# Score stacks in seven transfers of one to three parts, the first batch's parts on VectorE, a head's columns apart

## The chip, the cores and the metric

One core of a Trainium2 chip runs the whole program. The metric is the device time of one execution in microseconds (us), lower is better. TensorE (PE) does the matmuls, VectorE (DVE), ScalarE (ACT) and GpSimd (POOL) the elementwise work, and SyncE (SP) issues every DMA, in program order, on one queue.

## The reference, cut to what matters

Sixteen graphs of 512 nodes with 128 features go through four attention layers, each followed by a residual sum and a layer norm. The change touches the first layer only (eight heads of 16 columns), and the last layer norm.

```python
normed = layer_norm(x, gamma1, beta1)
qkv = normed.reshape(b_, n_, H, HD).transpose(0, 2, 1, 3)
scores = jnp.einsum('bhqd,bhkd->bhqk', qkv, qkv) * scale
masked = jnp.where(adj_matrix[:, None, :, :] > 0, scores, -jnp.inf)
attn = jax.nn.softmax(masked, axis=-1)
out = jnp.einsum('bhqk,bhkd->bhqd', attn, qkv)
...                                   # residual, second layer norm, MLP; three more attention layers
x = _layernorm(x + _L3_gnn_ref(...), axis=-1)     # ln_out in the kernel
```

The first layer's scores are wanted to float32 precision from bf16 matmuls. The kernel splits the normalized input q into three bf16 parts, h, m and l (high, middle, low), and a score is the sum of six products of parts: hh, hm, mh, mm, hl, lh. The six are one matmul with 96 contracted rows: the left stack `stL` holds six blocks of 16 rows (one block is one part of a head's 16 columns), the right stack `stR` the six partners.

## The kernel before, in words

Every engine walks one list of times, `course()`: each piece of work has an offset (in `SCORES`, `WEIGHTS`, `WHEN_SP`, `WHEN_POOL`, `WHEN_DVE` and so on) from the start of its batch, batches start 14 units apart, and on each engine the pieces stand in the program in the order of start plus offset. So about five batches are in flight, the order on each engine is fixed, and only semaphores decide when a piece runs. A piece that waits holds up all that stands behind it on its engine.

For batch b the part of the work that the change touches runs so:

- DVE: `ln1.stats` (L320, L323), the mean and variance of the input.
- POOL: `ln1.roots` (L330, L334), then `scale_here` (L348): four instructions of 128x128 that write `qn`; `q_affine` (L571, L575): times gamma, plus beta, into the value tile `VA`; `q_part` 0 to 2 (L564, L566, L588): three casts to bf16 into `QP` and two subtractions that leave the rest in `qn`.
- SP: `turn_parts` (L432): four transposing DMAs of `QP` into `qT`; `keep_parts` (L439): `qT` to `parts_dram` in device memory, one DMA; `stack` (L449): twelve DMAs, one for each 16-row block of `stL` and `stR`, 128 KB each. Behind `stack(0)` stand the loads of the constants, then the second batch's adjacency, the turning of the mask (L456), the second batch's `turn_parts`, and `max_rows` (L466), which writes the rows of maxima into `stR`.
- PE: `score` (L1066) waits for all stack loads of its batch before its first matmul. Later `weights` (L1093, L1094) computes the same scores again with the maxima and the mask added in; it waits for `max_rows`.
- DVE: `top` (L856) takes the maximum of each score tile as it comes out of PE. POOL splits the maxima (L597 to L603), PE turns them (L1157), ACT copies them to `mT` (L741), SP's `max_rows` moves them.

On DVE the first batch's mask (`make_bias0`, L882) and the presets (memsets, L823 to L833) stand between the first batch's statistics and the second batch's.

The end of a batch is `ln_out`: statistics on DVE, roots on POOL, `scale_here` (L348) on POOL into `xo`, `store` on SP (L484). For the last batch that is the end of the program, beside a flag that DVE computes (L979, L982).

Before the change a row of `parts_dram` is head times 16 plus column. One block of a stack therefore takes, for each of its 16 rows, eight pieces of 1 KB that lie 16 KB apart.

Of the kernel before, what the change touches and what calls it, by code (L numbers as in the profile page):

```python
# [13 lines left out]
P = 128  # L14
# [7 lines left out]
BIG = -9e15  # L22
TERMS_L = "hhhmml"
TERMS_R = "hmlhmh"
K0 = len(TERMS_L) * D0
KM = K0 + 3
STACK_LOADS = 2 * len(TERMS_L)
LSTACK_LOADS = 6
# [181 lines left out]
def adj_resnorm_kernel(nc, x, adj, gamma1, beta1, gamma2, beta2, W1, b1, W2, b2, Wl1, WTl1, bl1, al1,  # L210
                       a2s, a3s, out):
    ctx = ExitStack()
    with ctx:  # L213
# [89 lines left out]
        class Norm:  # L303


            def __init__(self, name, roots=4):
# [7 lines left out]
                self.done = steps(name + "_done", NT)  # L314

# [29 lines left out]
            def scale_here(self, pool, b, src, dst):  # L345
                pool.wait_ge(self.root.sem, self.root.upto(b, 2))  # L346
                for t in range(NT):
                    pool.tensor_scalar(dst[:, t, :], src[:, t, :], self.mv[:, t, 0:1], self.rs[:, t:t + 1],  # L348
                                       ALU.subtract, ALU.mult).then_inc(self.done.sem, 1)

        ln2, lnf, ln_x2, ln_x3 = (Norm(name) for name in ("ln2", "lnf", "ln_x2", "ln_x3"))
        ln1, ln_out, ln_g = (Norm(name, roots=2) for name in ("ln1", "ln_out", "ln_g"))

# [20 lines left out]
        def heads(m):  # L374
            return m.rearrange("p t (h d) -> p t h d", h=H0)

        def rows_of(t):
# [24 lines left out]
        def ring(use, b):  # L402
            return T[T_RANK[use, b] % RING_T]

        @block.sync
        def _(sp):
# [34 lines left out]
            def stack(b):  # L441
                sp.wait_ge(s_part, 16 * (b + 1))
                if b >= 2:
                    sp.wait_ge(s_score, scored("A", H0 - 1, b - 2))
                    sp.wait_ge(s_weigh, weighted("A", H0 - 1, b - 2))
                part = parts_dram[b % 2].rearrange("s (h d) n -> s d h n", d=D0)
                for st, terms in ((stL, TERMS_L), (stR, TERMS_R)):
                    for k, s in enumerate(terms):
                        sp.dma_start(st[b % 2][D0 * k:D0 * (k + 1), :, :], part["hml".index(s)]).then_inc(s_stack, 16)  # L449

# [31 lines left out]
            def store(b):  # L482
                sp.wait_ge(ln_out.done.sem, ln_out.done.upto(b, NT))
                sp.dma_start(tiles(out, b), xo[:, :, :]).then_inc(s_out, 16)  # L484
# [66 lines left out]
        def _(pool):  # L551
# [9 lines left out]

            def round_off(v, b, k, part, left, src):
                pool.wait_ge(v.sem, v.upto(b, k - 1))
                pool.tensor_copy(part, src).then_inc(v.sem, 1)  # L564
                pool.wait_ge(v.sem, v.upto(b, k))
                pool.tensor_tensor(left, src, part, ALU.subtract).then_inc(v.sem, 1)  # L566

            def q_affine(b):
                pool.wait_ge(s_qload, 16 * 2)
                pool.wait_ge(ln1.done.sem, ln1.done.upto(b, NT))  # L570
                pool.tensor_tensor(qn[:, :, :], qn[:, :, :], rows_of(g1b), ALU.mult).then_inc(q_v.sem, 1)  # L571
                pool.wait_ge(q_v.sem, q_v.upto(b, 1))
                if b >= 3:
                    pool.wait_ge(s_value, valued("A", H0 - 1, b - 3))
                pool.tensor_tensor(VA[b % 3][:, :, :, 0:D0], heads(qn[:, :, :]), heads(rows_of(be1b)),  # L575
                                   ALU.add).then_inc(q_v.sem, 1)

            def q_part(b, k):
                part = QP[:, :, k, :]
                if k == 0:  # L580
                    if b:
                        pool.wait_ge(s_qturn, 16 * NT * b)
                    round_off(q_v, b, 3, heads(part), heads(qn[:, :, :]), VA[b % 3][:, :, :, 0:D0])
                if k == 1:
                    round_off(q_v, b, 5, part, qn[:, :, :], qn[:, :, :])
                if k == 2:
                    pool.wait_ge(q_v.sem, q_v.upto(b, 6))
                    pool.tensor_copy(part, qn[:, :, :]).then_inc(q_v.sem, 1)  # L588

            def split(b, g):  # L590
# [36 lines left out]
            def l_parts(b):  # L627
                pool.wait_ge(s_xact, by_act("lsd", b))
                if b:
                    pool.wait_ge(s_lstack, 16 * LSTACK_LOADS * b)  # L630
                pool.tensor_copy(lpart["h"][:, :], lsd[:, :]).then_inc(lp_v.sem, 1)
                pool.wait_ge(lp_v.sem, lp_v.upto(b, 1))
                pool.tensor_tensor(lsd[:, :], lsd[:, :], lpart["h"][:, :], ALU.subtract).then_inc(lp_v.sem, 1)
                round_off(lp_v, b, 3, lpart["m"][:, :], lsd[:, :], lsd[:, :])
                pool.wait_ge(lp_v.sem, lp_v.upto(b, 4))
                pool.tensor_copy(lpart["l"][:, :], lsd[:, :]).then_inc(lp_v.sem, 1)

            for at in course():
# [15 lines left out]
                if (b := on(at, WHEN_POOL["out_roots"])) is not None:  # L654
                    ln_out.roots(pool, b)
                    if b:
# [8 lines left out]
                if (b := on(at, WHEN_POOL["ln1_roots"])) is not None:  # L665
                    ln1.roots(pool, b)
                    if b:
                        pool.wait_ge(q_v.sem, q_v.upto(b, 0))
                    ln1.scale_here(pool, b, xin[b % 3], qn)
                if (b := on(at, WHEN_POOL["q_affine"])) is not None:  # L670
                    q_affine(b)
                for k in range(3):
                    if (b := on(at, WHEN_POOL[f"q_part{k}"])) is not None:
                        q_part(b, k)

# [145 lines left out]
        def _(dve):  # L821
# [101 lines left out]
            def attend(k, xprev, b):  # L923
# [3 lines left out]
                if before:  # L927
                    norm = ln_x3 if OC_TURN[before - 1][0] == "C" else ln_out
                    dve.wait_ge(norm.done.sem, norm.done.upto(OC_TURN[before - 1][1], NT))
                dve.wait_ge(oc_r[k].sem, oc_r[k].upto(b, 1))  # L930
# [9 lines left out]
            for at in course():  # L940
# [345 lines left out]
```

## Time and profile before

| what | us |
|---|---|
| median of three runs | 1351.73 |
| lowest, highest | 1350.11, 1352.77 |
| the profiled execution, its own time | 1350.57 |
| its span | 1348.8 |
| busy in the span: PE, ACT, DVE, POOL | 1232.8, 1049.3, 1039.0, 634.9 |

The rows are one execution, taken by the hardware profiler. A row of the timeline gives the start, the duration, the engine (SPq is SP's queue), the line, the operation, the tiles written and read, the count, and in brackets how long the engine had been idle before and what ended that. [...] The share of DMA is the mean over 16 DMA engines.

### The profile page before, as it was taken

The numbers are of one execution on the slowest core, as the hardware profiler recorded it, in microseconds if no ns is written. First come the engines' busy times: TensorE is split into PE (matmuls) and PEld (weight loads), VectorE is DVE, ScalarE is ACT, GpSimd is POOL, SyncE is SP. The second block draws the span as 40 slices with busy tenths as digits, with TensorE's granted clock in tenths as the row PEclk, the third lists the DMA queues.
The fourth block names the chain that finished last, engine by engine and source line by source line (L and its number), as shares of the span: only waits on it lengthen the run. The fifth ranks groups of instructions, "written<-read, shape, count | busy, mean of one in ns | idle before, by whom it ended". The sixth has DMA issues, their size and how long they took to land. (4 is left out here: it accounts for less than half of the span.)

```text
span 1348.8 us, 27408 instructions
## 1 busy us (share of the span) xinstructions
PE 1232.8 (91%) x8884; PEld 734.8 (54%) x8974; DVE 1039.0 (77%) x2977; ACT 1049.3 (78%) x2257; POOL 634.9 (47%) x858
## 2 busy tenths in 40 slices
PE   0687999999999999999999999999999999998864
PEld 0123355666565565666565665656665655656543
DVE  5555879888888978888888978898888888575832
ACT  1145698979797988979797989979797979887842
POOL 4235263646554564645564554736465325242221
PEclk9988999999999999999999999999999999989986
DMA  4756252415352332605253523525152511010000
GB/s 100 136 93 133 69 103 56 97 29 107 69 107 69 87 77 65 111 23 99 67 107 69 106 61 81 90 60 109 21 107 68 99 27 41 10 48 2 17 17 9
DMA packets 145745, 95.83 MB, mean 71 GB/s; under 512 B 72128, under 2 KB 129088, under 8 KB 145600
## 3 DMA queue, kind: packets, MB, share of 16 engines
q1 hardware_dynamic: 145600, 94.03, 33.2%
q8 instruction: 74, 1.21, 0.4%
q14 instruction: 71, 0.58, 0.2%
HBM read 63.84 MB, written 14.68 MB: 58 GB/s over the span
## 5 line engine op out<-in xcount | busy, mean ns | idle before, releaser
L856 DVE CUSTOM_DVE_ANT_0 spill<-S,bias 128x512 bf16<-128x512 f32 x512 | 335.2, 685 | 105.1 <-PE S L1066 104.2
L721 ACT ACTIVATE PT<-T 128x512 f32<-128x512 f32 x512 | 281.1, 597 | 107.9 <-PE T L1094 56.0
L866 DVE CUSTOM_DVE_ANT_0 Y<-S,bias 128x512 f32<-128x512 f32 x384 | 254.5, 686 | 86.0 <-PE S L1066 68.8
L701 ACT ACTIVATE Y<-Y 128x512 f32<-128x512 f32 x384 | 275.1, 723 | 12.6 <-DVE Y L874 12.4
L723 ACT ACTIVATE PT<-T 128x512 f32<-128x512 f32 x384 | 207.2, 596 | 49.6 <-PE T L1105 47.7
L1066 PE MATMUL S<-stR,stL 96*128 96x512 bf16 x512 | 189.5, 399 | 52.4 <-DMA stR<-query_parts 50.8
L874 DVE SCALAR_TENSOR_TENSOR Y<-Y 128x2052 f32<-128x2052 f32 x96 | 222.4, 2316 | 2.4
L1105 PE MATMUL T<-identf,Y 128*128 128x128 f32 x1536 | 207.1, 279 | 11.7 <-ACT Y L701 7.4
L1105 PEld LDWEIGHTS T<-identf,Y 128*128 128x128 f32 x1536 | 177.7, 143 | 58.9 <-issue 30.4
L1093 PE MATMUL T<-stR,stL 99*128 99x512 bf16 x512 | 197.1, 385 | 8.7 <-issue 5.0
L1094 PE MATMUL T<-mask,identh 128*128 128x512 bf16 x422 | 162.0, 384 | 0.0
L1120 PE MATMUL OA<-PT,VA 128*32 128x512 f32 x1024 | 144.6, 603 | 0.0
L1142 PEld LDWEIGHTS OR<-x,PT 128*128 128x128 f32 x1024 | 127.2, 193 | 14.2 <-issue 7.2
L1066 PE MATMUL S<-xT,xaT 128*128 128x512 f32 x256 | 129.9, 617 | 3.2 <-ACT xT L741 3.2
L1142 PE MATMUL OR<-x,PT 128*128 128x128 f32 x1024 | 129.2, 278 | 0.7
L1066 PEld LDWEIGHTS S<-stR,stL 96*128 96x128 bf16 x512 | 49.1, 99 | 141.3 <-issue 90.7
L1093 PEld LDWEIGHTS T<-stR,stL 99*128 99x128 bf16 x512 | 50.3, 98 | 84.6 <-ACT PT L721 29.8
L1066 PE MATMUL S<-st1R,st1L 96*128 96x512 bf16 x256 | 87.3, 383 | 8.1 <-DVE Y L866 5.0
L597 POOL CAST MP<-mxA 128x16 bf16<-128x16 f32 x32 | 34.2, 1069 | 111.3 <-DVE mxA L856 111.3
L330 POOL TENSOR_SCALAR ln_out_ve<-ln_out_mv 128x4 f32<-128x4 f32 x16 | 3.7, 232 | 172.2 <-DVE ln_out_mv L323 172.2
L1094 PEld LDWEIGHTS T<-mask,identh 128*128 128x128 bf16 x512 | 50.7, 99 | 52.8 <-issue 7.1
L348 POOL TENSOR_SCALAR xo<-OC,ln_out_mv,ln_out_rs 128x128 f32<-128x128 f32 x64 | 76.2, 1202 | 3.1 <-POOL ln_out_rs L334 3.0
(130 smaller groups left out, 1894.3 us busy)
## 6 DMA issues: line engine op xcount, KB each, us to landing
adji<-in_adj SPq DMA_DIRECT2D x16, 1024.0 KB, 5.8
adjj<-in_adj SPq DMA_DIRECT2D x16, 1024.0 KB, 6.1
stL<-query_parts SPq DMA_DIRECT2D x96, 128.0 KB, 4.7
stR<-query_parts SPq DMA_DIRECT2D x96, 128.0 KB, 6.9
query_parts<-qT SPq DMA_DIRECT2D x16, 384.0 KB, 3.1
xin<-in_x SPq DMA_DIRECT2D x16, 256.0 KB, 3.5
layer_result<-x SPq DMA_DIRECT2D x16, 256.0 KB, 6.1
out<-xo SPq DMA_DIRECT2D x16, 256.0 KB, 6.4
```

Source lines behind the costliest of these rows:

```text
L701: act.activation(y, y, ACT.Exp, bias=Y[n % 2][:, i, N:N + 1], scale=-1.0, accum_out=total).then_inc(s_exp, 1)
L721: act.activation(dst, src, ACT.Exp, scale=D0 ** -0.5).then_inc(s_weighed, 1)
L723: act.activation(dst, src, ACT.Copy).then_inc(s_weighed, 1)
L856: dve.tensor_tensor_reduce(out=spill[:, n % NT, :], in0=src, in1=bias0[b % 2][:, i, :], scale=1.0, scalar=-3e38, op0=ALU.add, op1=ALU.max, ...
L866: dve.tensor_tensor_reduce(out=Y[r % 2][:, i, 0:N], in0=src, in1=bias1[b % 2][:, rows, :], scale=-1.0, scalar=3e38, op0=ALU.add, op1=ALU.m ...
L874: dve.scalar_tensor_tensor(out=Y[p][:, :, :], in0=Y[p][:, :, :], scalar=0.2, in1=Y[p][:, :, :], op0=ALU.mult, op1=ALU.min).then_inc(s_leak, 1)
L1066: pe.matmul(S[n % RING_S][:, :], lhsT, rhs, start=True, stop=True).then_inc(s_score, 1)
L1093: pe.matmul(dst[:, :], stL[b % 2][:, h, P * j:P * (j + 1)], stR[b % 2][:, h, :], start=True, stop=False)
L1094: pe.matmul(dst[:, :], identh[:, :], mask0[b % 2][:, j, :], start=False, stop=True).then_inc(s_weigh, 1)
L1105: ins = pe.transpose(dst[:, P * j:P * (j + 1)], Y[r % 2][:, i, P * j:P * (j + 1)], identf[:, :])
L1120: ins = pe.matmul(OA[W0 * h:W0 * (h + 1), :], VA[b % 3][:, j, GROUP * g + h, :], PT[n % 2][:, h, :], start=(j == 0), stop=(j == NT - 1))
L1142: ins = pe.matmul(OR[:, D * i:D * (i + 1)], PT[n % 2][:, i, P * j:P * (j + 1)], (x2 if kind == "C" else x3)[:, j, :], start=(j == 0), stop ...
```

## The change

The rows of `parts_dram` become column times eight plus head (`by_column`), so that a block's 16 rows of eight heads are one run in memory, 8 KB for each row of the stack, and several parts in a row are one run as well. The six products are put in another order, in which `stL` is h, then h m, then h m l, and `stR` is m, then h m l, then h, then h: seven transfers of 16, 32, 48, 16, 48, 16 and 16 rows. The bytes are the same, 768 KB for each stack. To lay the columns so, the casts of `q_part` write, and the subtractions read, `QP` with a step of eight bf16 elements (16 bytes) from one column of a head to the next.

`scale_here` becomes two instructions of 128x512 with broadcast operands, a subtraction and a multiplication, in place of four of 128x128. `round_off`, `q_affine` and `q_part` take the engine as an argument: for the first batch they, and `ln1`'s `scale_here`, run on DVE right behind the statistics, ahead of the mask and the presets; for the others they stay on POOL. The last batch's `ln_out.scale_here` runs on DVE behind its statistics, ahead of the flag.

```diff
-TERMS_L = "hhhmml"
-TERMS_R = "hmlhmh"
-K0 = len(TERMS_L) * D0
+TERMS_L = ("h", "hm", "hml")
+TERMS_R = ("m", "hml", "h", "h")
+TERMS = sum(map(len, TERMS_L))
+K0 = TERMS * D0
...
-STACK_LOADS = 2 * len(TERMS_L)
+STACK_LOADS = len(TERMS_L) + len(TERMS_R)
...
             def scale_here(self, pool, b, src, dst):
                 pool.wait_ge(self.root.sem, self.root.upto(b, 2))
-                for t in range(NT):
-                    pool.tensor_scalar(dst[:, t, :], src[:, t, :], self.mv[:, t, 0:1], self.rs[:, t:t + 1],
-                                       ALU.subtract, ALU.mult).then_inc(self.done.sem, 1)
+                over_row = [P, NT, D]
+                pool.tensor_tensor(dst[:, :, :], src[:, :, :], self.mv[:, :, 0:1].broadcast_to(over_row),
+                                   ALU.subtract).then_inc(self.done.sem, 1)
+                pool.wait_ge(self.done.sem, self.done.upto(b, 1))
+                pool.tensor_tensor(dst[:, :, :], dst[:, :, :], self.rs[:, :].rearrange("p (t a) -> p t a", a=1).broadcast_to(over_row),
+                                   ALU.mult).then_inc(self.done.sem, 1)
...
+        def by_column(m):
+
+            return m.rearrange("p t (d h) -> p t h d", h=H0)
...
+        def q_part(eng, b, k):
+            part, rest = by_column(QP[:, :, k, :]), heads(qn[:, :, :])
+            if k == 0:
+                if b:
+                    eng.wait_ge(s_qturn, 16 * NT * b)
+                round_off(eng, q_v, b, 3, part, rest, VA[b % 3][:, :, :, 0:D0])
+            if k == 1:
+                round_off(eng, q_v, b, 5, part, rest, rest)
+            if k == 2:
+                eng.wait_ge(q_v.sem, q_v.upto(b, 6))
+                eng.tensor_copy(part, rest).then_inc(q_v.sem, 1)
...
-                part = parts_dram[b % 2].rearrange("s (h d) n -> s d h n", d=D0)
-                for st, terms in ((stL, TERMS_L), (stR, TERMS_R)):
-                    for k, s in enumerate(terms):
-                        sp.dma_start(st[b % 2][D0 * k:D0 * (k + 1), :, :], part["hml".index(s)]).then_inc(s_stack, 16)
+                for st, runs in ((stL, TERMS_L), (stR, TERMS_R)):
+                    k = 0
+                    for run in runs:
+                        first = "hml".index(run[0])
+                        part = parts_dram[b % 2][first:first + len(run)].rearrange("s (d h) n -> (s d) h n", h=H0)
+                        sp.dma_start(st[b % 2][k:k + D0 * len(run), :, :], part).then_inc(s_stack, 16)
+                        k += D0 * len(run)
...
                 if (b := on(at, WHEN_POOL["out_roots"])) is not None:
                     ln_out.roots(pool, b)
-                    if b:
-                        pool.wait_ge(s_out, 16 * b)
-                    ln_out.scale_here(pool, b, OC, xo)
+                    if b < B - 1:
+                        if b:
+                            pool.wait_ge(s_out, 16 * b)
+                        ln_out.scale_here(pool, b, OC, xo)
...
                     ln_out.stats(dve, b, OC)
+                    if b == B - 1:
+                        dve.wait_ge(s_out, 16 * b)
+                        ln_out.scale_here(dve, b, OC, xo)
...
                     ln1.stats(dve, b, xin[b % 3])
+                    if b == 0:
+                        ln1.scale_here(dve, b, xin[b % 3], qn)
+                        q_affine(dve, b)
+                        for k in range(3):
+                            q_part(dve, b, k)
```

## Rows read from the trace of the kernel before

**Rows 1.** Windows: start:end, us, busy PE, PEld, DVE, ACT, POOL, PEclk, DMA, GB/s.

```profile
64.00:77.40 13.40, 8.16 (x46) 3.42 (x46) 5.63 (x24) 5.94 (x9) 3.94 (x9) 0.93 0.93 127
240.00:1200.00 960.00, 954.35 (x7103) 580.60 (x7176) 803.75 (x2313) 836.68 (x1810) 491.34 (x649) 1.00 0.35 74
```

**Rows 2.** Waits, whole span: the waiter, its releaser, total us, times, longest.

```profile
PE S L1066 <- DMA stR<-query_parts: 50.8, 5, 40.8
```

**Rows 3.** Timeline of PE: first weights, first scores of batches 1 and 2.

```profile
62.20 0.58 PE L1093 MATMUL T<-stR,stL 99*128 99x512 bf16 x1 [4.82 <-issue]
...
77.40 1.44 PE L1066 MATMUL S<-stR,stL 96*128 96x512 bf16 x3 [4.92 <-DMA stR<-query_parts]
...
126.09 0.88 PE L1066 MATMUL S<-stR,stL 96*128 96x512 bf16 x3 [4.52 <-DMA stR<-query_parts]
```

**Rows 4.** Timeline of all engines, the start of the program.

```profile
6.41 3.13 POOL L348 TENSOR_SCALAR qn<-xin,ln_mv,ln_rs 128x128 f32<-128x128 f32 x4
...
10.30 1.72 DVE L882 TENSOR_SCALAR bias<-adji 128x2048 bf16<-128x2048 int32 x1 [5.55 <-DMA adji<-in_adj]
...
17.02 0.61 POOL L588 CAST QP<-qn 128x512 bf16<-128x512 f32 x1
...
26.88 2.70 SPq L449 DMA_DIRECT2D stL<-query_parts  x6
...
28.93 0.80 DVE L320 BATCH_NORM_STATS2 ln_st<-xin 128x6 f32<-128x128 f32 x4
29.62 2.79 SPq L449 DMA_DIRECT2D stR<-query_parts  x6
...
41.44 0.69 DVE L856 CUSTOM_DVE_ANT_0 spill<-S,bias 128x512 bf16<-128x512 f32 x1 [11.44 <-PE S L1066]
41.44 0.61 POOL L588 CAST QP<-qn 128x512 bf16<-128x512 f32 x1
...
53.88 5.11 SPq L432 DMA_TRANSPOSE qT<-QP  x4
...
55.25 0.27 ACT L741 ACTIVATE mT<-T 48x128 bf16<-48x128 bf16 x1 [41.08 <-PE T L1157]
...
59.03 1.89 SPq L466 DMA_DIRECT2D stR<-mT  x3
```

**Rows 5.** Groups by shape (DVE, POOL): busy us, mean ns; idle before.

```profile
L915 DVE TENSOR_TENSOR cB<-T,rdB 128x512 f32<-128x512 f32 x16 | 11.1, 692 | 1.6
L842 DVE TENSOR_SCALAR w1s<-w1s,g2c 128x512 f32<-128x512 f32 x1 | 0.5, 466 | 0.0
L571 POOL TENSOR_TENSOR qn<-qn,g1b 128x512 f32<-128x512 f32 x16 | 20.4, 1274 | 0.8 <-POOL qn L348 0.5
```

**Rows 6.** DMA view, 2 to 11 us in 40 slices: the first adjacency's load.

```profile
GB/s 118 180 298 323 255 98 32 43 23 14 11 20 39 30 20 27 30 64 134 157 200 316 344 405 400 419 400 410 382 346 319 219 146 64 36 0 0 0 0 0
```

**Rows 7.** PE alone by stretch behind the second wait: busy, clock, DMA share, GB/s.

```profile
77.40:82.30 4.90, 4.90 (x12) 0.50 0.04 7
82.30:88.00 5.70, 5.70 (x34) 1.00 0.78 222
```

**Rows 8.** Timeline behind the third wait: the MLP's layer norm.

```profile
125.26 0.20 POOL L337 TENSOR_TENSOR lnf_shift<-lnf_minus,lnf_rs 128x4 f32<-128x4 f32 x1
...
127.46 1.64 ACT L342 ACTIVATE x<-sumx,lnf_shift,lnf_rs 128x128 f32<-128x128 f32 x4
...
129.98 1.06 PE L1151 MATMUL T<-identf,x 128*128 128x128 f32 x4
```

**Rows 9.** Timeline of POOL, the end of the program.

```profile
1342.04 3.13 POOL L348 TENSOR_SCALAR xo<-OC,ln_out_mv,ln_out_rs 128x128 f32<-128x128 f32 x4 [0.18 <-POOL ln_out_rs L334]
```

**Rows 10.** Timeline of a batch in steady flow: POOL's parts, its roots, PE.

```profile
642.10 1.16 POOL L566 TENSOR_TENSOR qn<-VA,QP 128x512 f32<-128x512 f32 x1
643.70 0.23 POOL L330 TENSOR_SCALAR ln_x_ve<-ln_x_mv 128x4 f32<-128x4 f32 x1 [0.45 <-DVE ln_x_mv L323]
...
649.52 0.60 PE L1151 MATMUL T<-identf,x 128*128 128x128 f32 x4
```

More of the change, by code:

```diff
@@ L303, in adj_resnorm_kernel, with __init__ @@
         class Norm:
-            def __init__(self, name, roots=4):
+            def __init__(self, name, roots=4, passes=NT):
                 self.st, self.mv = sb(name + "_st", [P, NT, 6]), sb(name + "_mv", [P, NT, 2])
@@ L313, in __init__ @@
                 self.root = steps(name + "_root", roots)
-                self.done = steps(name + "_done", NT)
+                self.passes, self.done = passes, steps(name + "_done", passes)
             def stats(self, dve, b, src):
@@ L346, in scale_here @@
                 pool.wait_ge(self.root.sem, self.root.upto(b, 2))
-                for t in range(NT):
-                    pool.tensor_scalar(dst[:, t, :], src[:, t, :], self.mv[:, t, 0:1], self.rs[:, t:t + 1],
-                                       ALU.subtract, ALU.mult).then_inc(self.done.sem, 1)
+                over_row = [P, NT, D]
[4 more added lines that the diff above has]
+                                   ALU.mult).then_inc(self.done.sem, 1)
         ln2, lnf, ln_x2, ln_x3 = (Norm(name) for name in ("ln2", "lnf", "ln_x2", "ln_x3"))
-        ln1, ln_out, ln_g = (Norm(name, roots=2) for name in ("ln1", "ln_out", "ln_g"))
+        ln1, ln_out = (Norm(name, roots=2, passes=2) for name in ("ln1", "ln_out"))
+        ln_g = Norm("ln_g", roots=2)
         ctx.enter_context(nc.allow_non_contiguous_dma(reason="columns of a few hundred constants, once"))
@@ L403, in ring, with round_off, q_affine @@
             return T[T_RANK[use, b] % RING_T]
+        def round_off(eng, v, b, k, part, left, src):
+            eng.wait_ge(v.sem, v.upto(b, k - 1))
+            eng.tensor_copy(part, src).then_inc(v.sem, 1)
+            eng.wait_ge(v.sem, v.upto(b, k))
+            eng.tensor_tensor(left, src, part, ALU.subtract).then_inc(v.sem, 1)
+        def q_affine(eng, b):
+            eng.wait_ge(s_qload, 16 * 2)
+            eng.wait_ge(ln1.done.sem, ln1.done.upto(b, 2))
+            eng.tensor_tensor(qn[:, :, :], qn[:, :, :], rows_of(g1b), ALU.mult).then_inc(q_v.sem, 1)
+            eng.wait_ge(q_v.sem, q_v.upto(b, 1))
+            if b >= 3:
+                eng.wait_ge(s_value, valued("A", H0 - 1, b - 3))
+            eng.tensor_tensor(VA[b % 3][:, :, :, 0:D0], heads(qn[:, :, :]), heads(rows_of(be1b)),
+                               ALU.add).then_inc(q_v.sem, 1)
+        def q_part(eng, b, k):
[9 more added lines that the diff above has]
+                eng.tensor_copy(part, rest).then_inc(q_v.sem, 1)
         @block.sync
@@ L482, in store @@
             def store(b):
-                sp.wait_ge(ln_out.done.sem, ln_out.done.upto(b, NT))
+                sp.wait_ge(ln_out.done.sem, ln_out.done.upto(b, 2))
                 sp.dma_start(tiles(out, b), xo[:, :, :]).then_inc(s_out, 16)
@@ L560, in _ @@
             pool.wait_ge(s_const, 6)
[L562 to L580, printed above, removed]
-                    if b:
[L582 to L588, printed above, removed]
             def split(b, g):
@@ L633, in l_parts @@
                 pool.tensor_tensor(lsd[:, :], lsd[:, :], lpart["h"][:, :], ALU.subtract).then_inc(lp_v.sem, 1)
-                round_off(lp_v, b, 3, lpart["m"][:, :], lsd[:, :], lsd[:, :])
+                round_off(pool, lp_v, b, 3, lpart["m"][:, :], lsd[:, :], lsd[:, :])
                 pool.wait_ge(lp_v.sem, lp_v.upto(b, 4))
@@ L655, in _ @@
                     ln_out.roots(pool, b)
-                    if b:
-                        pool.wait_ge(s_out, 16 * b)
-                    ln_out.scale_here(pool, b, OC, xo)
+                    if b < B - 1:
+                        if b:
+                            pool.wait_ge(s_out, 16 * b)
+                        ln_out.scale_here(pool, b, OC, xo)
                 if (b := on(at, WHEN_POOL["add_up"])) is not None:
@@ L668, in _ @@
                         pool.wait_ge(q_v.sem, q_v.upto(b, 0))
-                    ln1.scale_here(pool, b, xin[b % 3], qn)
-                if (b := on(at, WHEN_POOL["q_affine"])) is not None:
-                    q_affine(b)
+                        ln1.scale_here(pool, b, xin[b % 3], qn)
+                if b := on(at, WHEN_POOL["q_affine"]):
+                    q_affine(pool, b)
                 for k in range(3):
-                    if (b := on(at, WHEN_POOL[f"q_part{k}"])) is not None:
-                        q_part(b, k)
+                    if b := on(at, WHEN_POOL[f"q_part{k}"]):
+                        q_part(pool, b, k)
             def general_pool(b):
@@ L928, in attend @@
                     norm = ln_x3 if OC_TURN[before - 1][0] == "C" else ln_out
-                    dve.wait_ge(norm.done.sem, norm.done.upto(OC_TURN[before - 1][1], NT))
+                    dve.wait_ge(norm.done.sem, norm.done.upto(OC_TURN[before - 1][1], norm.passes))
                 dve.wait_ge(oc_r[k].sem, oc_r[k].upto(b, 1))
```

## The prediction, made before the changed kernel was run

> **What bounds the kernel now.** I read the busy times by stretch first. In steady flow PE is busy 954.35 us of 960 at full clock, with ACT next at 836.68 [rows 1]: PE is the bound, and the change gives it neither less nor more to do, since a stack keeps its 96 rows and all matmuls stay. A gain can come only from the stretches in which PE has nothing to do: the start, the filling of the pipeline and the end. The waits come second: PE waits 50.8 us for stack loads, five times, 40.8 us of it at the start [rows 2]. The timeline of PE shows the two other long ones, 4.92 us ahead of batch 1's first scores and 4.52 us ahead of batch 2's [rows 3]; the last two come to 0.6 us together. Third, the timeline of the start shows what comes before the first score: POOL makes the first batch's parts from 6.41 to 17.63 us, SP turns and keeps them, and its twelve stack issues run from 26.88 to 32.41 [rows 4]. The last byte lands at 40.8. Behind its stack issues SP goes on without a pause to the rows of maxima at 59.03 [rows 4], on whose landing PE's first weights start at 62.20 [rows 3].
>
> The program's own time is 1350.57, 1.8 over its span, and 1.2 under the median of the runs. The sum is made against 1350.57, and the prediction is then put on the median.
>
> **Parts on VectorE (first batch).** POOL's chain of 11.2 us [rows 4] goes. DVE does nine instructions instead: six with two operands (two scalings, two affine, two subtractions) at 0.69, the row of a 128x512 product, and three casts, for which no row exists; the nearest is a 128x512 instruction with one operand, 0.47 [rows 5]. With eight handoffs of 0.08, estimated from the gaps of POOL's own chain, that is 4.15 + 1.4 + 0.6 = 6.2, done at 12.6: 5.0 us earlier. Dearer casts (0.69) cost 0.7. The mask waited for its data until 10.30 [rows 4] and would now start at 12.6. So the presets and batch 1's statistics, 28.93 before [rows 4], come 2.3 us later, and the statistics, 1.1 us long, end at 32.3. That is covered as long as the first score tile isn't there before: it came to DVE at 41.44 [rows 4].
>
> **Seven transfers.** An issue costs 0.46 us (12 in 5.5 us [rows 4]) whatever it moves, so five fewer free SP 2.3 us earlier. With the 5.0 above, all behind the stack on SP comes 7.3 us earlier: the turning of batch 1's parts (53.88 before) at 46.6, the rows of maxima at 51.7. Neither finds its data late. POOL's parts of batch 1, done at 42.05 before [rows 4], are done near 43.9 (2.3 late by DVE's statistics, less 0.5 for the new scaling). The maxima, in `mT` at 55.52 [rows 4], come as much earlier as DVE's first tile. For that the landing counts. A stack took 13.4 to 13.9 us from its first issue to PE's start (26.88 to 40.8; 64.0 to 77.4). While the second stack moves, the DMA engines are 0.93 busy at only 127 GB/s [rows 1], but with the 1 MB adjacency, in 2 KB rows on 128 partitions, they reached 400 to 419 [rows 6]. At that rate 1.57 MB take 3.9 us, plus some 2.5 from issue to first landing: 6.4. The range is thus 6.4 to 13.4. I take 9, nearer to the fast end, since pieces grow from 1 KB to 8 KB, but each transfer still reaches only 16 to 48 partitions. The first stack then lands at 21.9 + 9 = 30.9, DVE is free at 32.3, and the tile that came at 41.44 comes 9.1 earlier, the maxima at 46.4, ahead of SP's 51.7. So SP sets PE's first weights: **7.3 us earlier**.
>
> [...]
>
> **Second wait (batch 1).** PE would have come at 72.48; all is 7.3 earlier, the stack's issue too, and the landing after 9 instead of 13.4 us leaves a wait of 0.5 in place of 4.92. Next late is DVE, which reads each tile for 0.69 [rows 4] and has batch 2's statistics at this place in its program; I take off half a tile for it. **4.0 us**.
>
> **Third wait (batch 2).** 4.8 us sooner landed would remove all 4.52. But the MLP's layer norm is next late: POOL's shift was ready at 125.46, ACT needs 1.64, PE transposed that result at 129.98 [rows 8]. Without the wait PE would come to it at 129.98 - 4.52 = 125.5, but the result is there at 125.46 + 1.64 = 127.1 at best: a gain of at most 2.8. ACT, which started at 127.46, gains 2.0. I take **2.3 us**.
>
> **Clock.** Behind the second wait PE's granted clock is 0.50, the lower of its levels, until 82.3, then 1.00 [rows 7]; it was idle for 4.92 us before. After the third it is the same. At 1.00 those 12 matmuls would take some 2.4 us less, were they not paced in part by DVE. I take 0.5 a wait, from 0 to 1.2: **1.0 us** for both.
>
> **The end.** POOL's last scaling, 3.13 us [rows 9], becomes two DVE instructions at 0.69 and a handoff: **1.6 us**. The flag on DVE comes about 3 us later than now, still ahead of the landing of the output.
>
> **POOL in later batches.** Scaling becomes two instructions of 1.27 [rows 5] in place of four that take 3.13 [rows 9], 0.5 us less for each norm. PE bounds, so nothing is counted. The steps of 16 bytes in `QP` have no row. Nearest are the same instructions with unit steps, so I take no extra; the other end stands among the rivals.
>
> Sum: 7.3 + 4.0 + 2.3 + 1.0 + 1.6 = 16.2, hence 1334.4 against 1350.57, and with the 1.2 to the median about **1335**.
>
> **Rivals.** (a) *The transfers stay slow* (13.4 us), because narrow targets and not the pieces limit them. Their full share at 127 GB/s allows it; the adjacency speaks against only in part, as its target is wide. The first tile comes at 21.9 + 13.4 + 0.6 = 35.9, 5.5 earlier, and the maxima still ahead of SP: 7.3 stays. Both later waits and the clock stay. 7.3 + 1.6 = 8.9: 1343.
>
> (b) *Strided parts are slow.* Three casts and two subtractions for which the step is 16 bytes run at half speed on DVE: 3 x 0.47 + 2 x 0.69 = 2.8 us more, a gain of 13.4: 1338. [...] No row of this trace shows it.
>
> (c) *Slower: the same steps on POOL, in every batch.* In steady flow the cast and the subtraction of the first part stand directly ahead of the x2 norm's roots, before which POOL idles 0.45 us [rows 10]. The roots take about 1.8, ACT's scaling 1.64 as in [rows 8], and PE transposes at 649.52 [rows 10]: 649.52 - 643.70 - 1.8 - 1.64 leaves 2.3 to spare. If the two (0.61 + 1.16 [rows 4, 10]) took over 2.7 us longer, 2.5 times their time, PE would wait. From 3.2 times on (3.9 us longer, a wait of 1.2 in each of 14 batches) it costs more than all gains; at four times it is 5.3 - 2.7 = 2.6 us in 14 batches: 1335 + 36 = 1371. Against it: the first cast reads from `VA` with a gap behind every 16 columns, the third from the unbroken `qn`, and the third's 0.61 [rows 4] is what the trace shows for the first too; but neither writes with a step.
>
> (d) *The change doesn't bite*: a contiguous source spreads over few DMA engines. From 17 us for a stack on, the later waits grow by more than the start and the end gain. At 60% of today's rate it takes 22: the first tile comes at 44.5, the weights 0.4 earlier than now, and each later wait is 8.6 longer: 17.2 - 0.4 - 1.6 = 15 slower, 1367.
>
> **Chances.** Forecast 0.63, with a range of its own of 1329 to 1340 (DMA at 6.4 us and no clock loss at one end, half of the later waits left at the other); (a) 0.17, (b) 0.12, (c) 0.05, (d) 0.03. The range from 1329 to 1344 takes in (a) and (b). About 0.2% (2.7 us) is what runs of this kernel can tell from no change: faster 0.92, same 0.03, slower 0.05.
>
> **What would show it.** Right: nine DVE instructions from 6.4 to about 12.6; stack issues from about 21.9, seven of them; PE's first score near 31; first weights near 55; no DMA wait over 1 us ahead of batches 1 and 2, and a new one ahead of the x1 transposes; steady busy time as before. Wrong: a landing over 12 us after the first issue, casts over 1 us, PE under 99% in steady flow. The prediction fails most easily where a chain that I call covered (batch 1's parts, the presets) is not.

## The result and the profile after

The changed kernel takes 1361.04 us (median; 1358.77 to 1362.5) against 1350.11 for the kernel before on the same chip: a ratio of 1.0076, with an interval from 1.0058 to 1.0093. It is 0.76% slower, where 1335 us and a gain were forecast. The profiled execution has a span of 1357.8 us, against 1348.8.

Windows of the changed kernel (columns as in [rows 1]; PEclk is the granted clock of PE as a share of its full one): the first batch's second norm, and steady flow.

```profile
160.00:240.00 80.00, 74.46 (x552) 42.74 (x559) 62.38 (x184) 63.90 (x138) 43.60 (x52) 0.96 0.31 80
240.00:1200.00 960.00, 949.82 (x7030) 572.94 (x7104) 802.53 (x2293) 826.60 (x1787) 540.12 (x601) 1.00 0.32 74
```

The steady row answers the second of [rows 1]. PE lost 4.5 us of busy time in 960, and POOL is 49 us busier. The prediction had both stay as they were.

Waits of the changed kernel: the waiter, its releaser, total us, times, longest.

```profile
PE S L1088 <- DMA stR<-query_parts: 40.6, 3, 36.1
PE T L1173 <- ACT x L344: 21.6, 16, 6.4
PE T L1179 <- POOL MP L616: 4.8, 1, 4.8
```

The first row answers [rows 2]: the waits for stacks did shrink, from 50.8 to 40.6 us. The second one was 13.2 us in five waits before; eleven new ones have come. The third, for the parts of the maxima, is new in its size (1.1 us before).

Groups by shape on POOL, batches 1 to 15: busy us, mean ns; idle before.

```profile
L417 POOL CAST QP<-VA 128x512 bf16<-128x512 f32 x15 | 37.5, 2497 | 0.4
L441 POOL CAST QP<-qn 128x512 bf16<-128x512 f32 x15 | 37.2, 2482 | 0.1
L419 POOL TENSOR_TENSOR qn<-VA,QP 128x512 f32<-128x512 f32 x15 | 23.5, 1566 | 1.2
```

The cast that takes 0.61 us in [rows 4] takes 2.49, 4.1 times as long, and the subtraction of [rows 10] 1.57 in place of 1.16.

Timeline of the start of the changed kernel, which answers [rows 3] and [rows 4].

```profile
9.29 1.30 DVE L417 CAST QP<-VA 128x512 bf16<-128x512 f32 x1
...
14.16 1.30 DVE L441 CAST QP<-qn 128x512 bf16<-128x512 f32 x1
...
24.70 1.27 SPq L489 DMA_DIRECT2D stL<-query_parts  x3
26.02 1.81 SPq L489 DMA_DIRECT2D stR<-query_parts  x4
...
49.35 2.45 POOL L441 CAST QP<-qn 128x512 bf16<-128x512 f32 x1
51.39 1.54 POOL L610 CAST MP<-mxA 128x16 bf16<-128x16 f32 x1
...
51.83 5.07 SPq L470 DMA_TRANSPOSE qT<-QP  x4
53.84 0.30 PE L1179 MATMUL T<-identh,MP 128*48 128x128 bf16 x1 [4.78 <-POOL MP L616]
...
60.12 0.58 PE L1115 MATMUL T<-stR,stL 99*128 99x512 bf16 x1 [4.04 <-issue]
...
73.31 0.81 PE L1088 MATMUL S<-stR,stL 96*128 96x512 bf16 x3 [2.49 <-DMA stR<-query_parts]
...
120.80 0.81 PE L1088 MATMUL S<-stR,stL 96*128 96x512 bf16 x3 [2.05 <-DMA stR<-query_parts]
```

DVE ends the first parts at 15.5 (17.63 before). POOL ends those of batch 1 at 51.8, where it ended them at 42.05 before. Two things queue behind that: the parts of the maxima on POOL itself, for which PE waits 4.78 us, and the turning on SP, which starts at 51.83. PE's first weights come 2.1 us earlier than in [rows 3]. The waits of 4.92 and 4.52 us there are 2.49 and 2.05.

Timeline of a batch in steady flow, which answers [rows 10].

```profile
646.35 2.50 POOL L417 CAST QP<-VA 128x512 bf16<-128x512 f32 x1
648.92 1.57 POOL L419 TENSOR_TENSOR qn<-VA,QP 128x512 f32<-128x512 f32 x1
650.28 1.30 DVE L903 TENSOR_SCALAR bias<-adjj 128x2048 bf16<-128x2048 int32 x1
650.58 1.09 POOL L332 TENSOR_SCALAR ln_x_ve<-ln_x_mv 128x4 f32<-128x4 f32 x1
...
653.38 1.65 ACT L344 ACTIVATE x<-cB,ln_x_shift,ln_x_rs 128x128 f32<-128x128 f32 x4 [1.43 <-POOL ln_x_shift L339]
655.08 0.66 PE L1173 MATMUL T<-identf,x 128*128 128x128 f32 x4 [0.46 <-ACT x L344]
```

POOL has no idle time left ahead of the roots. ACT waits 1.43 us for the shift and PE 0.46 us for ACT.

**The ledger.** SP issues the rows of maxima twice in each batch, always behind the same work, so the start of each such issue, compared between two kernels, tells how far one is ahead. For the changed kernel against the one before:

```
stretch                                    change here   ahead by then
start to first rows (56.95, before 59.03)     -2.08          2.08
second wait            (17.73 for 20.44 us)   -2.71          4.79
behind it              (24.15 for 22.18)      +1.97          2.82
third wait             (23.33 for 25.94)      -2.61          5.43
next two               (64.83 for 64.02)      +0.81          4.62
first batch's x2 norm  (42.32 for 36.67)      +5.65         -1.03
steady flow, batch after batch, about +0.92   +9.5         -10.50
tail                                          -1.5          -9.0
```

The last entry is the difference of the spans, 1348.8 - 1357.8.

The +0.81 of the next two stretches is the rest of two things that nearly cancel. Behind the third wait PE is back at its full clock sooner (a mean of 0.81 in place of 0.67 up to the same matmuls), which gives 1.0 us from the ledger's cut on (1.2 from PE's start; below, under the clock). Then it waits 1.8 us longer for the stack `st1R`, whose parts (`lph`, `lpm`, `lpl`) POOL makes from `lsd` in between its casts of `q_part`. The first row is the kernel before, the second the changed one:

```profile
148.58 0.59 PE L1066 MATMUL S<-st1R,st1L 96*128 96x512 bf16 x2 [1.18 <-DMA st1R<-lpl]
...
143.95 0.59 PE L1088 MATMUL S<-st1R,st1L 96*128 96x512 bf16 x2 [3.00 <-DMA st1R<-lpl]
```

In the runs below this wait is 1.2 us where the casts are short (elements in a row, old layout) and 2.8 us with the layout alone, so it is another price of the steps.

### The profile page after: what moved, and what is told of

Its sections match the earlier page's. It is cut to its first block and busy times, and to the rows that moved or that the text cites. A ratio compares the mean times of both kernels' runs of the same rounds, so it can differ in the third digit from the quotient of the medians.

```text
span 1357.8 us, 27264 instructions
## 1 busy us (share of the span) xinstructions
PE 1237.8 (91%) x8884; PEld 734.2 (54%) x8974; DVE 1057.8 (78%) x2988; ACT 1048.6 (77%) x2257; POOL 690.4 (51%) x783
## 5 line engine op out<-in xcount | busy, mean ns | idle before, releaser
L715 ACT ACTIVATE Y<-Y 128x512 f32<-128x512 f32 x384 | 275.0, 723 | 12.8 <-DVE Y L888 12.6
L888 DVE SCALAR_TENSOR_TENSOR Y<-Y 128x2052 f32<-128x2052 f32 x96 | 228.4, 2380 | 2.4
L1088 PE MATMUL S<-stR,stL 96*128 96x512 bf16 x512 | 189.5, 399 | 42.4 <-DMA stR<-query_parts 40.6
L1164 PEld LDWEIGHTS OR<-x,PT 128*128 128x128 f32 x1024 | 127.2, 193 | 14.2 <-issue 7.2
L1088 PEld LDWEIGHTS S<-stR,stL 96*128 96x128 bf16 x512 | 49.1, 99 | 130.4 <-issue 78.9
L610 POOL CAST MP<-mxA 128x16 bf16<-128x16 f32 x32 | 60.9, 1904 | 90.3 <-DVE mxA L870 90.3
L332 POOL TENSOR_SCALAR ln_x_ve<-ln_x_mv 128x4 f32<-128x4 f32 x32 | 19.5, 609 | 154.6 <-DVE ln_x_mv L325 153.6
L625 POOL TENSOR_TENSOR cB<-cB,x 128x512 f32<-128x512 f32 x16 | 20.4, 1273 | 118.3 <-DVE cB L929 118.3
```

The source lines that it names most:

```text
L715: act.activation(y, y, ACT.Exp, bias=Y[n % 2][:, i, N:N + 1], scale=-1.0, accum_out=total).then_inc(s_exp, 1)
L888: dve.scalar_tensor_tensor(out=Y[p][:, :, :], in0=Y[p][:, :, :], scalar=0.2, in1=Y[p][:, :, :], op0=ALU.mult, op1=ALU.min).then_inc(s_leak, 1)
L1088: pe.matmul(S[n % RING_S][:, :], lhsT, rhs, start=True, stop=True).then_inc(s_score, 1)
L1164: ins = pe.matmul(OR[:, D * i:D * (i + 1)], PT[n % 2][:, i, P * j:P * (j + 1)], (x2 if kind == "C" else x3)[:, j, :], start=(j == 0), stop ...
```

## The experiments

In all of them a ratio is that to the kernel before on the same chip. A figure of the ledger is from here on the start of SP's issue less its start in the kernel before, so minus is ahead. The expectations name three theories on the loss with letters. S: the steps of 16 bytes make POOL late. T: the scaling in two instructions costs it. D: the larger transfers disturb others. Two more are on why a stack lands no sooner: N, the set of partitions that a transfer writes limits it, one transfer behind another; P, its pieces or the number of engines do.

**Elements in a row.** `QP` keeps its new layout, but each instruction goes through its elements in the order of `QP`, so that it writes 128 neighbours; the first cast and subtraction then read `VA` with a step of 128 bytes instead.

```diff
-            part, rest = by_column(QP[:, :, k, :]), heads(qn[:, :, :])
+            part, rest = (m.rearrange("p t (d h) -> p t d h", h=H0) for m in (QP[:, :, k, :], qn[:, :, :]))
...
-                round_off(eng, q_v, b, 3, part, rest, VA[b % 3][:, :, :, 0:D0])
+                round_off(eng, q_v, b, 3, part, rest, VA[b % 3][:, :, :, 0:D0].rearrange("p t h d -> p t d h"))
```

> The changed kernel with one difference: the casts and subtractions of the parts go through a head's elements in the other order, so that QP is written (and the rest kept in qn) in one unbroken row, and only the first cast and the first subtraction read VA with a step. Theory S (the 16-byte steps in QP make POOL late: casts 2.49 in place of 0.61, subtractions 1.57 in place of 1.15): the second and third cast fall back to 0.6 and the second subtraction to 1.15, PE's waits for the x2 norm in steady flow (0.46 per batch) and the lost 0.9 us per batch go, time 1337 to 1346. Rival T (the scaling in two instructions, whose second takes up to 2.97 beside DVE, costs the time): about as the changed kernel, 1358 to 1362. Rival D (larger transfers disturb other DMAs or bring nothing): also 1356 to 1362.

Measured: 1340.09 us, ratio 0.9903 [0.9883, 0.9922], span 1339.8. Groups on POOL; two casts of the first batch on DVE, the first with steps in its reads, the second without; and PE's first weights:

```profile
L417 POOL CAST QP<-VA 128x512 bf16<-128x512 f32 x15 | 16.2, 1082 | 0.4
L417 POOL CAST QP<-qn 128x512 bf16<-128x512 f32 x15 | 9.2, 610 | 0.2
L419 POOL TENSOR_TENSOR qn<-VA,QP 128x512 f32<-128x512 f32 x15 | 21.7, 1446 | 1.2
...
9.79 0.64 DVE L417 CAST QP<-VA 128x512 bf16<-128x512 f32 x1
...
11.53 0.43 DVE L417 CAST QP<-qn 128x512 bf16<-128x512 f32 x1
...
55.45 0.59 PE L1115 MATMUL T<-stR,stL 99*128 99x512 bf16 x1 [4.80 <-issue]
```

One change of order turns 0.8% slower into 1.0% faster. Casts that read and write in a row are back at 0.61, first weights come 6.75 us earlier than before (7.3 forecast), and the ledger stays at -8.5 to -9.3 through steady flow: no loss per batch is left. S is right as to the loss; T and D, which both forecast 1356 us or more for this kernel, fall. The first batch's x2 norm still costs 2.3 us (-10.84 to -8.53).

**The old layout and twelve transfers, the rest of the change kept.**

```diff
-TERMS_L = ("h", "hm", "hml")
-TERMS_R = ("m", "hml", "h", "h")
+TERMS_L = "hhhmml"
+TERMS_R = "hmlhmh"
...
-            part, rest = by_column(QP[:, :, k, :]), heads(qn[:, :, :])
+            part, rest = heads(QP[:, :, k, :]), heads(qn[:, :, :])
...
```

> The changed kernel with the old layout: a head's columns together, twelve transfers of one part; the first batch's parts and the last scaling stay on VectorE, the scaling stays in two instructions. Theory S: no POOL instruction is slow, steady flow as in the kernel before; the start gains some 4 us (parts on VectorE), the end 1.5; both later stack waits stay at 4.9 and 4.5: 1343 to 1347. Rival T: the loss stays, 1355 to 1362. Rival D: as S, since the transfers are the old ones; e1 tells S and D apart.

Measured: 1344.75 us, 0.995 [0.9929, 0.9971]. The scaling in two instructions, the same as in the changed kernel, does no harm: the ledger goes from -5.98 to -4.73 in the steady flow, in a few steps and not by so much a batch. T falls here too.

**The layout and the seven transfers alone**, put into the kernel before: the hunks on `TERMS_L`, `TERMS_R`, the stack loads and `by_column`, nothing on DVE.

> The kernel before with the new layout and the seven transfers alone: all parts on POOL, scaling in four instructions. Theory S: the first batch's parts come 6.4 us later (three casts at +1.88, two subtractions at +0.4), SP's five issues give back 2.3, the two later waits shrink by some 4.5 together, steady flow loses 0.9 per batch and 5.6 around batch 3: 1360 to 1370. Rival T: no loss in steady flow, 1343 to 1350. Rival D: 1352 to 1362, with POOL not the cause.

Measured: 1365.72 us, 1.0094 [1.0074, 1.0113]. The ledger is behind already at the first rows (+3.70), since the slow casts now stand in POOL's first batch too, and it loses about 0.92 a batch, up to 14.56. This part, as it stands, carries the whole loss.

**The first part later**, behind the x2 roots, where [rows 10] has it ahead of them.

```diff
-    "q_part0": -6.3125, "q_part1": -4.736328125, "q_part2": -3.6171875, "combine_a": 27.54296875,
+    "q_part0": -5.0, "q_part1": -4.736328125, "q_part2": -3.6171875, "combine_a": 27.54296875,
```

> The changed kernel with one due time moved: POOL makes the first part of batch b+4 (cast and subtraction, 4.1 us with steps) behind the roots of the x2 norm and not ahead of them; nothing gets cheaper. Theory S with the place that the prediction named (the x2 norm waits behind the strided pair): the waits of PE for the x2 scaling (0.46 per batch, 2.98 at batch 0) go, the pitch returns from 75.7 to 74.8, 1344 to 1350. If the steps cost through another place (the stack of logits, SP's turning of the parts): 1356 to 1364. Rival T: 1356 to 1362.

Measured: 1395.3 us, 1.0312 [1.0291, 1.0334]. Waits of this kernel:

```profile
PE S L1088 <- DMA st1R<-lpl: 31.2, 14, 7.0
...
PE T L1173 <- ACT x L344: 13.6, 5, 6.4
```

The waits for x in steady flow are gone, as the theory says, but PE waits 14 times for the stack `st1R`, whose parts POOL makes behind the first part. The ledger loses 3.65 us a batch, and no theory had forecast a time over 1364. Moved behind one chain that PE waits for, the same slow work falls in front of another.

**How much lateness the roots bear.** To the kernel with its elements in a row POOL gets more work in each batch from 1 on: two or four casts of `VA` into a tile that nobody reads (0.61 us each, unit steps), ahead of the first part's cast, or two ahead of the second part, behind the roots (`EXTRA, AT` is 2, 0, then 4, 0, then 2, 1).

```diff
+EXTRA, AT = 2, 0
...
+        def linger(eng, b):
+            for i in range(EXTRA):
+                if b > 1 or i:
+                    eng.wait_ge(x_v.sem, x_v.upto(b - 1, i))
+                eng.tensor_copy(heads(extra[:, :, :]), VA[b % 3][:, :, :, 0:D0]).then_inc(x_v.sem, 1)
...
+            if b and k == AT:
+                eng.wait_ge(q_v.sem, q_v.upto(b, 2))
+                linger(eng, b)
```

> The kernel with the elements in a row, and in each batch from 1 on POOL casts VA twice more into a tile that nobody reads (0.61 us each, 1.4 with gaps), ahead of the first part's cast and so ahead of the x2 norm's roots. From the start of POOL's sum cB+x to the ready shift it took 5.34 us before, 6.68 with the elements in a row, 8.13 in the changed kernel; here it should be about 8.06. Theory 'what stands ahead of the roots': as late as in the changed kernel, so PE waits some 0.4 us for x in each batch and the pitch goes from 74.8 to 75.6 or 75.7; about 13 x 0.9 = 11 us and up to 1.4 at batch 1's parts: 1351 to 1353. Theory 'all of POOL's work': the changed kernel had 5.7 us more of it in a batch, this has 1.4, a quarter: pitch +0.2, about 1343. The slack of the prediction (2.7 us over before) would just not be used up: 1340 to 1342.

> The same with four more casts (2.8 us) ahead of the roots: the shift 9.4 us behind the start of the sum. Theory 'what stands ahead of the roots': a wait of 0.4 + 1.4 = 1.8 us in each batch; if the pitch grows by no more than the wait beyond the first 0.9, it is 77.1, 13 x 2.3 = 30 us and up to 2.8 at the start: 1369 to 1373. Should the pitch grow by twice the wait, 78.4 and about 1387. Theory 'all of POOL's work': half of what the changed kernel had more: about 1346.

> The two more casts of the first of these three kernels, but ahead of the second part, behind the x2 roots. Theory 'what stands ahead of the roots': no wait for x, pitch 74.8, 1340 to 1342 (batch 1's parts may cost up to 1.4). Theory 'all of POOL's work': the same as with two ahead of the roots, about 1343. Third: they delay the parts of l on POOL, which come after the second part, and PE waits for their stack instead: up to 1.4 in each batch, 1358.

Measured: 1349.68 us, 0.9981 [0.9966, 0.9995]; 1367.56, 1.0101 [1.0081, 1.0121]; 1339.6, 0.9898 [0.9881, 0.9916]. PE's transposes of x in the first and the second of the three:

```profile
642.34 0.66 PE L1185 MATMUL T<-identf,x 128*128 128x128 f32 x4 [0.37 <-ACT x L347]
```

```profile
655.82 0.66 PE L1185 MATMUL T<-identf,x 128*128 128x128 f32 x4 [1.55 <-ACT x L347]
```

Beside the others, in us: from the start of POOL's sum `cB+x` to the end of its shift, PE's wait for x in a steady batch, and the pitch of a batch from the ledger.

```
kernel                       sum to shift   wait for x   pitch
before                           5.34          none       74.8
elements in a row                6.68          none       74.8
two more casts behind roots      6.68          none       74.8
two more casts ahead             8.04          0.37       75.6
the changed kernel               8.13          0.46       75.7
four more casts ahead            9.22          1.55       76.8
```

From 8.04 to 9.22 wait and pitch both grow by 1.2 us, one for one. Drawn back on that line, the wait begins at 7.67, 2.33 us over the kernel before. Two casts ahead of the roots do to the pitch what the whole change does; behind them they do nothing. So what stands ahead of the roots is the cause, and not POOL's work as a whole. Wherever there is a wait, the pitch is 0.43 to 0.46 us longer than the wait accounts for, and PE's timelines show where that goes. From the start of its matmuls ahead of the transposes (`OR`, 653.57 in the changed kernel) to the matmul behind them (655.57) it takes 2.00 us, with 0.46 of wait, and 1.32 before (648.63 to 649.95), where the transposes start 0.16 us before the `OR` matmuls end: 0.22 more than the wait. The next two groups (`wlT` and the transposes of `OT`, 656.66 to 658.21) take 1.55 in place of 1.33, and a weight load there waits 0.28 for ACT: another 0.22. For the first of these three kernels the loss was over-forecast by 1.3 to 3.3 us: that kernel comes to the first batch's x2 norm 13.67 us ahead, the one with the elements in a row 10.84.

**What limits a stack's transfers.** All on the kernel with the elements in a row: the same twelve transfers as before, but from the new layout with its rows of 8 KB, and seven transfers with the right-hand terms split otherwise.

```diff
-TERMS_L = ("h", "hm", "hml")
-TERMS_R = ("m", "hml", "h", "h")
+TERMS_L = ("h", "h", "m", "h", "m", "l")
+TERMS_R = ("m", "h", "m", "l", "h", "h")
```

> The kernel of e1 with the new layout (8 KB in a row) but twelve transfers of one part, as many as before the change. Theory N: a stack takes 13.4 to 14.5 us as before the change, since each transfer has 16 target rows; the later waits return to 4.5 to 5, SP loses five issues at the start: 1344 to 1348. Theory P: the time of a stack stays near 11.6, only the five issues are lost: 1341 to 1343.

```diff
-TERMS_R = ("m", "hml", "h", "h")
+TERMS_R = ("ml", "h", "hm", "h")
```

> The kernel of e1 with the same six products, seven transfers and bytes, but stR cut as m l, h, h m, h (32, 16, 32, 16 rows) in place of m, h m l, h, h, so that no transfer has 48 rows within partitions 16 to 63. From first issue to PE's start a stack takes 11.4 to 11.7 us in the changed kernel and e1, at about 138 GB/s as before the change. Theory N (the set of target partitions limits each transfer, and they go one behind the other): 10.0 to 10.9 us, PE's waits ahead of batches 1 and 2 fall from 2.5 and 2.0 to about 1.3 and 0.8: 1336 to 1339. Theory P (pieces and engines limit, not the partitions): unchanged, 11.4 to 11.7, 1339 to 1342.

Measured: 1346.71 us, 0.9972 [0.9957, 0.9986]; 1336.68, 0.99 [0.9879, 0.9921]. Timeline of the second stack, in the first and then in the second:

```profile
59.33 2.64 SPq L489 DMA_DIRECT2D stL<-query_parts  x6
...
73.61 1.44 PE L1088 MATMUL S<-stR,stL 96*128 96x512 bf16 x3 [5.70 <-DMA stR<-query_parts]
```

```profile
55.33 1.25 SPq L489 DMA_DIRECT2D stL<-query_parts  x3
...
65.38 0.81 PE L1088 MATMUL S<-stR,stL 96*128 96x512 bf16 x3 [1.12 <-DMA stR<-query_parts]
```

From first issue to PE's start this second stack takes 14.3 us in twelve transfers even with long pieces, 11.3 in the change's seven with the elements in a row, and 10.1 in the other seven; over the first three stacks it is 14.2 to 14.7, 11.2 to 11.7 and 10.1 to 10.7. The bytes and the count of seven are the same in the last two; what differs is how many rows of the right-hand stack a transfer writes (16, 48, 16, 16 or 32, 16, 32, 16) and where it begins. That this split counts is shown by these two, and that longer pieces don't help by the twelve: with 1 KB they took 13.4 to 13.9 us before the change. So P falls as to the pieces; the number of DMA engines is not told apart by any run here. From twelve to seven the count and the split change together; how much of those 3 us is the count's alone stays open. The last kernel has the lowest median of all and beats both kernels. Against the elements in a row its waits for stacks are 1.4 us shorter at the second batch, and its span is 5.5 us shorter; but the ratios, 0.99 and 0.9903, from two chips on which the kernel before differs by 2.0 us, don't tell the two apart.

N is met as to the time, with 10.1 to 10.7 us for its 10.0 to 10.9, a range that was the author's estimate. Its cause is not shown as such: the two kernels with seven transfers differ in how much a transfer moves as well as in where it writes, and no run tells whether a stack's transfers go one behind another.

**The first batch back on POOL**, with the elements in a row.

```diff
-                if b := on(at, WHEN_POOL["q_affine"]):
+                if (b := on(at, WHEN_POOL["q_affine"])) is not None:
...
-            if b == 0:
-                ln1.scale_here(dve, b, xin[b % 3], qn)
-                q_affine(dve, b)
```

> The kernel of e1 with the first batch's scaling and parts back on POOL. By the prediction's step the parts on VectorE are worth the whole of their earlier end (4.5 us in e1: 13.1 in place of 17.6), since SP's chain from them to PE's first weights has no pause: first weights 4 to 5 us later than in e1, 1343 to 1346. If the start is covered by something else (VectorE's presets, POOL's parts of batch 1): less than 2 us, 1339 to 1342.

Measured: 1342.25 us, 0.9946 [0.9924, 0.9967], span 1339.7.

```profile
59.40 0.58 PE L1110 MATMUL T<-stR,stL 99*128 99x512 bf16 x1 [4.76 <-issue]
```

First weights come 3.95 us later than with VectorE's help. Of that about 2 us are left in steady flow, and the two profiled executions end at 1339.8 and 1339.7. The medians are 2.2 us apart, and the ratios, from two chips, 0.9946 and 0.9903. That the parts on VectorE gain 4 us at the start is shown; how much of it reaches the end, from none by the profiled executions to all of it by the ratios, stays open.

## Why the prediction was wrong

**POOL in later batches: the step that failed.** It read: "The steps of 16 bytes in `QP` have no row. Nearest are the same instructions with unit steps, so I take no extra". The three casts and two subtractions take 10.6 us a batch and not 4.9, and PE waits for what stands behind them: 0.46 us for x in each batch of steady flow, 2.98 at the first, 1.8 more for one `st1R`, 4.78 for the first maxima. The prediction had bounded this from one side only: it priced such steps on VectorE at half speed, a size that no row gave, and on POOL named four times as the far end and gave it 0.05. Measured on the cast: 4.1 times on POOL (0.61 to 2.49) and 3.0 times on VectorE (0.43 in the kernel with the elements in a row, to 1.30). The argument against, that a cast which reads with gaps costs no more, rested on reads, and the prediction itself remarked that no row writes with a step.

**Rival (c)** named the right place and the right chain. It found 2.3 us to spare from the roots to PE, and the casts on POOL put that at 2.33; with the idle 0.45 us ahead of the roots the pair could grow by 2.7. The pair, cast and subtraction, grew by 2.3 us, to 2.3 times its time and not the 2.5 that (c) asked for a wait, so by its sum it would just have been hidden. But the sum to the shift became 2.79 longer, 5.34 to 8.13. The pair, moved later, pushed the first root onto VectorE's 1.30 us transform of an adjacency (650.28 above), and the root took 1.09 in place of the 0.23 of [rows 10]; the 0.45 of idle time went the other way. Its threshold for a loss, 3.9 us, also took all the other gains for granted, of which only 4.6 us of the start's and the 1.5 of the end were there.

**First weights: 7.3 forecast, 2.1 measured.** "POOL's parts of batch 1 ... are done near 43.9": at 51.8, for the same reason, and SP's turning was free at 49.1 but waited for them. The prediction had called this the cover that fails most easily, and it did. With the elements in a row the step gives 6.75, so its arithmetic, the five issues of 0.46 among it, was right. The parts on VectorE were off by the steps, 1.30 a cast and not 0.47, 1.07 a subtraction and not 0.69: done at 15.5 and not 12.6. That is rival (b), which came in at 2.9 us for the 2.8 of its price.

**The two waits.** 4.0 and 2.3 were forecast; PE's waits shrank by 2.4 and 2.5 (2.7 and 2.6 in the ledger). A stack takes 11.4 us and not 9: I put it near the fast end because the pieces grow, and longer pieces didn't help (14.3 us for twelve of them). The second term was too large for that reason; the third was held by the same landing (2.05 left), not by the layer norm.

**The clock: +1.0 forecast for both waits, about nothing gained.** Behind the second wait PE's granted clock was 0.50 for 4.9 us and then 1.00 [rows 7]. In the changed kernel it is lower for longer:

```profile
73.31:78.31 5.00, 4.80 (x13) 0.60 0.03 6
78.31:84.00 5.69, 5.69 (x25) 0.76 1.06 251
```

The ledger's stretch behind this wait has the same 115 matmuls, busy for 24.00 and not 22.03 us. But it begins 1.4 us behind PE's start here and 2.1 before, so it doesn't hold all of the lower level. From PE's start to the same group of matmuls (the first on `OA`), PE alone, first behind the second wait and then behind the third, the kernel before ahead of the changed one each time:

```profile
77.40:86.17 8.77, 8.77 (x30) 0.72 0.29 81
...
73.31:83.34 10.03, 9.83 (x29) 0.66 0.55 142
...
126.09:136.39 10.30, 10.01 (x33) 0.67 0.60 151
...
120.80:129.93 9.13, 8.66 (x32) 0.81 0.48 143
```

So 1.3 us are lost behind the second and 1.2 gained behind the third. Each wait was about half as long as before; behind the one the lower level lasted longer, behind the other shorter, and no run tells what decides that. With the elements in a row the second comes out much the same (0.57 and 0.78 in windows like the first two, the ledger's stretch 23.98 us long); with two more casts ahead of the roots the stretch takes 21.70.

At the first batch's x2 norm PE waits 2.98 us in place of 0.20, before and after:

```profile
202.86 0.66 PE L1151 MATMUL T<-identf,x 128*128 128x128 f32 x4 [0.20 <-ACT x L342]
...
201.03 1.11 PE L1173 MATMUL T<-identf,x 128*128 128x128 f32 x4 [2.98 <-ACT x L344]
```

The clock over that stretch is 0.92 and not 1.00, and 5.65 us go for 2.78 of waiting.

**The end** was right: POOL's 3.13 [rows 9] became two instructions of 0.69 on VectorE, and the tail is 1.5 us shorter (1.6 forecast). Other kernels with the same tail end within some 2 us of one another, so the agreement is no closer than that.

Put together: 4.6 of the 14.6 us that the start was to bring were there, the first batch's x2 norm cost 5.65, and steady flow took some 9.5.

## What to carry to other kernels

A layout that makes transfers long can be paid for by the engine that writes it: here a cast on POOL took 2.49 us in place of 0.61. Before the price is set at nothing, look for a row that writes with that step, and if there is none, try the instruction with its writes in a row and the step in its reads (1.08 us here). For an engine that is half idle, ask which of its instructions stand ahead of the chain that the bound engine waits for: there two more casts cost 0.8 us a batch, behind it nothing. Of a stack's transfers, look at how its rows are split over them before the length of its pieces: seven in another split took 10.1 us in place of 11.3, and twelve with pieces of 8 KB took 14.3 where they took 13.4 to 13.9 with 1 KB.

## What the runs showed of the hardware

- With a step of 16 bytes in what it writes, a cast of 128x512 to bf16 took 4.1 times its time on POOL (0.61 to 2.49) and 3.0 times on VectorE (0.43 to 1.30). With a step of 128 bytes in what it reads it took 1.8 times on POOL (0.61 to 1.08) and 1.5 times on VectorE (0.43 to 0.64).
- Beside VectorE's transform of the 128x2048 adjacency an instruction of POOL took 0.9 to 1.1 us longer: the first root in the changed kernel (1.09 for 0.23) and with two more casts ahead of it (1.30), the third root (1.98 for 1.04) with the elements in a row, the second cast (1.60; 0.61 elsewhere) in the kernel before, of which a timeline of steady flow shows:

```profile
645.34 1.26 DVE L889 TENSOR_SCALAR bias<-adjj 128x2048 bf16<-128x2048 int32 x1
...
645.46 1.60 POOL L564 CAST QP<-qn 128x512 bf16<-128x512 f32 x1
```

And with the elements in a row:

```profile
635.34 1.98 POOL L336 TENSOR_TENSOR ln_x_rs<-ln_x_ve,mhalf 128x4 f32<-128x4 f32 x1
...
636.06 1.22 DVE L903 TENSOR_SCALAR bias<-adjj 128x2048 bf16<-128x2048 int32 x1
```

With four more casts ahead of the roots it is the transform that takes longer, 2.40 us, where it took 1.22 with two more; POOL's subtraction beside it keeps its 1.45, and the root behind that takes 1.09:

```profile
649.79 1.45 POOL L422 TENSOR_TENSOR qn<-VA,QP 128x512 f32<-128x512 f32 x1
...
649.92 2.40 DVE L915 TENSOR_SCALAR bias<-adjj 128x2048 bf16<-128x2048 int32 x1
...
651.32 1.09 POOL L335 TENSOR_SCALAR ln_x_ve<-ln_x_mv 128x4 f32<-128x4 f32 x1
```

Which of the two starts first doesn't tell which one takes longer. POOL's root starts 0.72 us ahead of the transform with the elements in a row, and the root is the longer one, while the transform keeps its 1.22; POOL's subtraction starts 0.13 us ahead in the last pair, and there it is the transform.
- In the three kernels in which PE waits for x in each batch, the batch grew by 0.43 to 0.46 us more than the wait shows, at 0.37, 0.46 and 1.55 us of wait alike. In the changed kernel 0.22 of it is at the wait, where the transposes no longer overlap the matmuls ahead (by 0.16 us before), and 0.22 behind it, where a weight load waits 0.28 us for ACT.
